# Target attention on one core: the last round's third tile is spread by VectorE, its denominators follow the products, and its last value tile arrives in three loads

**Profile.** How to read it: one execution, slowest core, us unless ns; L and a number is a source line. 1 busy time by engine, 2 the same in 40 slices (tenths; PEclk the granted TensorE clock), 3 DMA queues, 4 the chain that set the end, 5 groups by cost and what they waited for, 6 DMA issues and landing times.

```text
span 513.9 us, 16839 instructions
## 1 busy us (share of the span) xinstructions
PE 359.1 (70%) x7251; PEld 334.3 (65%) x7251; DVE 432.5 (84%) x309; ACT 72.7 (14%) x311; POOL 311.2 (61%) x168
## 2 busy tenths in 40 slices
PE   1937659496776949679496776939668494756845
PEld 0837548495766939668495766939668494756834
DVE  0899999988988988888988888988888988888860
ACT  2221111111011110111111011110111111011011
POOL 3476665756665665665656665665665656665652
PEclk9996576756566575665757566575665758576678
DMA  8999999999999999999999999999999999999991
GB/s 327 392 428 427 425 417 423 431 423 426 429 425 424 431 429 423 426 430 424 425 429 430 423 427 430 420 429 429 427 422 431 428 422 428 430 427 420 428 423 67
DMA packets 23361, 212.71 MB, mean 414 GB/s; under 512 B 4656, under 2 KB 6832, under 8 KB 6960
## 3 DMA queue, kind: packets, MB, share of 16 engines
q1 hardware_dynamic: 20736, 211.77, 97.8%
q10 hardware_dynamic: 2608, 0.69, 0.6%
HBM read 211.93 MB, written 0.52 MB: 413 GB/s over the span
## 4 chain that ended last, share of the span: by engine, by line
DMA 69%; PE 16%; issue 6%; DVE 4%; POOL 2%; ACT 1%; POOLq 1%; SPq 0%; ACTq 0%; DVEq 0%
DMA value<-in_r_item_values 68%; PE cross L447 11%; PE mask_ps L413 3%; POOL spread L185 2%; DVE dots L248 2%; DVE key L243 2%; DMA wi_sb<-in_L_rec_W_item 1%; POOLq L44 1%; PE query L393 0%; PE mixed_ps L456 0%; PE out_ps L468 0%; PE denom_ps L463 0%; ACT target_t L293 0%; PE cross L402 0%; SPq L146 0%
## 5 line engine op out<-in xcount | busy, mean ns | idle before, releaser
L447 PE MATMUL cross<-value,spread 128*32 128x64 f32 x6400 | 183.2, 305 | 129.8 <-issue 68.8
L447 PEld LDWEIGHTS cross<-value,spread 128*32 128x32 f32 x6400 | 168.8, 168 | 135.1 <-issue 133.8
L248 DVE TENSOR_REDUCE dots<-key 128x50 f32<-128x3200 f32 x64 | 223.1, 3486 | 2.2
L243 DVE TENSOR_TENSOR key<-key,query 128x2432 f32<-128x2432 f32 x64 | 171.8, 2685 | 53.9 <-DMA key<-in_r_item_keys 40.3
L185 POOL TENSOR_TENSOR spread<-weights,own 128x1600 f32<-128x1600 f32 x64 | 184.4, 2881 | 47.1 <-ACT weights L337 47.1
L175 POOL TENSOR_TENSOR key<-key,query_sb 128x768 f32<-128x768 f32 x64 | 116.3, 1819 | 145.5 <-DMA key<-in_r_item_keys 136.6
L413 PE MATMUL mask_ps<-mask_f,place 128*128 128x50 f32 x512 | 110.2, 410 | 3.7 <-issue 2.3
L413 PEld LDWEIGHTS mask_ps<-mask_f,place 128*128 128x128 f32 x512 | 107.5, 323 | 6.5 <-issue 6.4
L363 ACT COPY crossed<-cross 128x64 f32<-128x64 f32 x64 | 13.5, 212 | 282.9 <-PE cross L447 282.9
L393 PE MATMUL query<-w_query,target_rep 64*128 64x64 f32 x128 | 28.7, 363 | 4.5 <-ACT target_rep L298 3.0
L393 PEld LDWEIGHTS query<-w_query,target_rep 64*128 64x128 f32 x128 | 23.7, 260 | 9.9 <-issue 5.3
(11 more groups left out here) (32 smaller groups left out, 75.0 us busy)
## 6 DMA issues: line engine op xcount, KB each, us to landing
key<-in_r_item_keys SPq DMA_DIRECT2D x64, 1600.0 KB, 24.3
value<-in_r_item_values SPq DMA_DIRECT2D x64, 1600.0 KB, 27.3
mask_raw<-in_r_mask SPq DMA_DIRECT2D x1, 1500.0 KB, 18.0
out<-out_sb ACTq DMA_DIRECT2D x16, 32.0 KB, 8.0
target_sb<-in_r_target_key SPq DMA_DIRECT2D x1, 384.0 KB, 11.6
target_sb<-in_r_target_key ACTq DMA_DIRECT2D x1, 128.0 KB, 7.9
mask_raw<-in_r_mask SPq DMA_DIRECT2D x1, 100.0 KB, 7.9
wt_sb<-in_L_rec_W_target ACTq DMA_DIRECT2D x1, 16.0 KB, 6.9
```

Of the source, the lines that this page charges most:

```text
L243: nc.vector.tensor_tensor(key_sb[j][:, PI:, :], key_sb[j][:, PI:, :], q.unsqueeze(1).to_broadcast([P, LI - PI, D]), ALU.mult).then_inc(mul ...
L248: nc.vector.tensor_reduce(out=dots[:, k, h * LI:(h + 1) * LI], in_=key_sb[j][:, :, :], axis=AX.X, op=ALU.add).then_inc(summed, 1)
L447: last = nc.tensor.matmul(cross[j % 2][q:q + TB, 0:D], spread[:, j, i, :], value_sb[j][:, i * D:(i + 1) * D], start=(i < COLS), stop=(i >= ...
```

**Old kernel.**

| what | value |
|---|---|
| time, median of 3 runs | 515.51 us (515.44 to 515.68) |
| time of the profiled execution | 515.65 us |
| its span in the trace | 513.9 us |
| busy share of the span: PE, DVE, POOL, ACT | 70%, 84%, 61%, 14% |
| DMA over the span | 414 GB/s; 67 GB/s in the last fortieth |
| chain that ended last: transfers of the value tiles | 68% of the span |
| VectorE's multiply of 128 x 2432 elements (L243), mean of 64 | 2685 ns |
| last round, second tile: pause of TensorE inside its products, ended by no releaser | 1.21 us, to 501.63 us |
| last round: end of the fold behind the second tile (L456, begun at 502.22 us) | 502.52 us |
| last round: first and second exponential of the second pair of tiles begin | 498.32 and 498.65 us |
| the last fold (L456), the last copy (L345), the projection (L468), the division (L353) begin | 510.53, 510.87, 511.18, 511.65 us |

**Task.**

```python
# target_key (2048, 64), item_keys and item_values (2048, 200, 64), mask (2048, 200), W_* (64, 64)
scaler = jnp.float32(D) ** 0.5
q = target_key @ W_target.T
k = jnp.einsum('bld,ed->ble', item_keys, W_item)
v = jnp.einsum('bld,ed->ble', item_values, W_value)
scores = jnp.einsum('bd,bld->bl', q, k) / scaler
scores = scores + -100000000.0 * (1.0 - mask.astype(scores.dtype))
w = jax.nn.softmax(scores, axis=1)
return jnp.einsum('bl,bld->bd', w, v)
```

**Change tried.** In the last round alone: VectorE, instead of GpSimd, spreads the weights of the third tile, and TensorE waits for it by a semaphore of its own. GpSimd spreads the fourth tile and the sums. The matmul of the denominators goes from ahead of the third tile's products to behind the fourth tile's. The last value tile is loaded by three transfers, of 24, 16 and 10 of its 50 items, and TensorE waits for each piece ahead of the first product that reads it.

```diff
--- before.py
+++ after.py
@@ -22,6 +22,8 @@
     LEAD = 3
 
     PI = 12
+
+    PIECES = [(0, 24), (24, 40), (40, 50)]
 
     COLS = 4
     SQ = 32
@@ -91,6 +93,7 @@
 
         keys_in = [sem(f"keys_in{j}") for j in range(RT)]
         values_in = [sem(f"values_in{j}") for j in range(RT)]
+        pieces_in = [sem(f"pieces_in{n}") for n in range(len(PIECES))]
         mask_in, mask_rest_in, weights_in, wv_in, target_in, target_rest_in = (
             sem("mask_in"), sem("mask_rest_in"), sem("weights_in"), sem("wv_in"), sem("target_in"),
             sem("target_rest_in"))
@@ -110,6 +113,8 @@
             sem("masked"), sem("peaked"), sem("turned"), sem("grouped"), sem("shift_ready"))
         exps_ready = sem("exps_ready")
         spread_ready, sums_spread = sem("spread_ready"), sem("sums_spread")
+
+        vector_spread = sem("vector_spread")
         denom_ready, recip_ready = sem("denom_ready"), sem("recip_ready")
         cross_ready, cross_copied, picked = sem("cross_ready"), sem("cross_copied"), sem("picked")
         mixed_copied, out_ready, out_stored = sem("mixed_copied"), sem("out_ready"), sem("out_stored")
@@ -143,7 +148,12 @@
 
                     if not first:
                         sp.wait_ge(cross_ready, RT * (r - 1) + j + 1)
-                    sp.dma_start(value_sb[j][:, :], values_v[RT * r + j]).then_inc(values_in[j], 16)
+                    if left == 0 and j == RT - 1:
+                        for n, (i0, i1) in enumerate(PIECES):
+                            sp.dma_start(value_sb[j][:, i0 * D:i1 * D],
+                                         values_v[RT * r + j, :, i0 * D:i1 * D]).then_inc(pieces_in[n], 16)
+                    else:
+                        sp.dma_start(value_sb[j][:, :], values_v[RT * r + j]).then_inc(values_in[j], 16)
 
             load_keys(0, 0, True)
             sp.dma_start(mask_raw[:, 0, :], mask_v[:, 0, :]).then_inc(mask_in, 16)
@@ -185,6 +195,10 @@
                 nc.gpsimd.tensor_tensor(
                     spread[:, j, :, :], weights[:, k, h, :].unsqueeze(2).to_broadcast([P, LI, TB]),
                     own[:, :].unsqueeze(1).to_broadcast([P, LI, TB]), ALU.mult).then_inc(spread_ready, 1)
+                spread_sums(r, j, first)
+
+            def spread_sums(r, j, first):
+                k, h = j // ST, j % ST
                 if h == ST - 1:
                     if not first:
                         pool.wait_ge(denom_ready, r)
@@ -202,7 +216,7 @@
                 spread_weights(r, 1, first)
                 if left:
                     multiply(r + 1, 0)
-                spread_weights(r, 2, first)
+                    spread_weights(r, 2, first)
                 if left:
                     multiply(r + 1, 1)
                 spread_weights(r, 3, first)
@@ -274,6 +288,12 @@
                                         ).then_inc(shift_ready, 1)
 
             rounds(dve, body)
+
+            dve.wait_ge(exps_ready, RT * ROUNDS - 1)
+            dve.wait_ge(cross_ready, RT * (ROUNDS - 1) - 1)
+            nc.vector.tensor_tensor(
+                spread[:, RT - 2, :, :], weights[:, GR - 1, 0, :].unsqueeze(2).to_broadcast([P, LI, TB]),
+                own[:, :].unsqueeze(1).to_broadcast([P, LI, TB]), ALU.mult).then_inc(vector_spread, 1)
             invert(ROUNDS - 1)
 
         @block.scalar
@@ -436,13 +456,23 @@
             pe.wait_ge(fold_ready, 1)
             pe.wait_ge(ones_set, 1)
 
-            def cross_products(r, j, first):
+            def cross_products(r, j, first, left):
                 tile = RT * r + j
-                pe.wait_ge(spread_ready, tile + 1)
-                pe.wait_ge(values_in[j], 16 * (r + 1))
+                if left == 0 and j == RT - 2:
+                    pe.wait_ge(vector_spread, 1)
+                elif left == 0 and j == RT - 1:
+                    pe.wait_ge(spread_ready, tile)
+                else:
+                    pe.wait_ge(spread_ready, tile + 1)
+                if not (left == 0 and j == RT - 1):
+                    pe.wait_ge(values_in[j], 16 * (r + 1))
                 if not (first and j < 2):
                     pe.wait_ge(cross_copied, tile - 1)
                 for i in range(LI):
+                    if left == 0 and j == RT - 1:
+                        for n, (i0, i1) in enumerate(PIECES):
+                            if i == i0:
+                                pe.wait_ge(pieces_in[n], 16)
                     q = i % COLS * TB
                     last = nc.tensor.matmul(cross[j % 2][q:q + TB, 0:D], spread[:, j, i, :],
                                             value_sb[j][:, i * D:(i + 1) * D], start=(i < COLS),
@@ -469,9 +499,11 @@
 
             def body(r, first, left):
                 for j in range(RT):
-                    if j == 2:
+                    if j == 2 and left:
                         denominators(r, first)
-                    cross_products(r, j, first)
+                    cross_products(r, j, first, left)
+                    if j == RT - 1 and not left:
+                        denominators(r, first)
                     if j == 0 and left:
                         make_query(r + 1, 1, False)
                     elif j == 1 and left:
```

**Outcome.** The kernel now needs 0.5% less time.

The changed kernel took 513.08 us (median of 7 runs, 512.68 to 514.87) against 515.51 us before: 2.43 us less, ratio 0.995 with an interval of 0.9938 to 0.9962. The profiled execution took 512.68 us with a span of 510.9 us, 3.0 us under the span before; it is the shortest of the seven, so its trace shows the change at its best.

What follows compares the result with a forecast made beforehand. Value and key transfers set the pace until about 500 us, then the last round's chain through GpSimd. Products ending 3.6 us earlier, less 0.4 us for denominators and 0.2 us for smaller packets, gave 512.5 us (511.9 to 514.0 us).

Steps and rivals of the forecast that it cites:

- Its third tile: Last round: products start near 502.55 us rather than 505.16 us and take 1.69 us at full clock, ending near 504.3 us.
- the products end 3.6 us earlier: End of the last round: the fourth tile's products finish at 506.6 us instead of 510.2 us.
- 0.4 us for the denominators: End of the last round: denominators, now ahead of the last two folds, give back about 0.4 us of the gain.
- smaller packets: Last value tile's load in pieces: 0.2 us taken off the 3.2 us gain for smaller packets.
- VectorE's spread (done near 500.7 us): Last round, third tile: can start from about 498.85 us, takes an estimated 1.8 us, done near 500.7 us.
- the landing of the value tile: Last round: the third value tile lands at 502.4 us, so its products start near 502.55 us.
- GpSimd's spread ends near 502.3 or near 504 us: Last round, fourth tile: ends near 502.3 us, or near 504 us if VectorE and GpSimd hinder each other; early enough.
- The fourth tile's end: Last round: last piece lands at 506.2 us, then a fifth of the products, 0.35 us, gives 506.6 us.
- The clock: TensorE, last round: half clock (3.0 us a tile) gives about 514.2 us; with two more 1.2 us pauses, about 515.6 us.

**Why the prediction was right in its sum and wrong in what earned it.**

**The main cause.** Of the three edits, the place of the denominators made the kernel faster. Moved alone into the kernel before, it gave 513.38 us against 515.88 us beside it (ratio 0.996, interval 0.9946 to 0.9973), where the whole change gave 513.08 us against 515.51 us (0.995, 0.9938 to 0.9962). Before, TensorE was free at 502.52 us, the third value tile had landed at 502.4 us, and the third tile's weights were spread at about 501.7 us (498.82 us plus one spread of 2.88 us). It stood still only because the matmul of the denominators was next in its order and waited for sums that GpSimd spreads behind the fourth tile, at 504.50 us. Nothing in the products reads the denominators; the last division does.

**The sum held, in part by misses that cancel.** The prediction said 512.5 us, 511.9 to 514.0 us, 3.0 us less than before; measured were 513.08 us, 2.43 us less, and 2.97 us less in the profiled execution (512.68 against 515.65 us), the shortest of seven. Its third tile was to start near 502.55 us, started at 502.74 us, and took 1.65 us where 1.69 us were set. But it had the products end 3.6 us earlier, and ScalarE's copy behind them began 3.07 us earlier (507.20 against 510.27 us). It then took off 0.4 us for the denominators and 0.2 us for smaller packets: the denominators cost 0.06 us, and a cost of smaller packets does not show, as it took 16.1 us from the first issue to the last landing with three pieces and 16.2 us with one load. That the profiled execution comes within 0.1 us of the forecast gain is luck.

**What earned it was put down wrongly.** The prediction described the end before the change rightly, as a wait for GpSimd's two spreads, the sums and the denominators behind them. But it then worked out the new start of the third tile from VectorE's spread (done near 500.7 us) and the landing of the value tile (502.4 us), and put the move of the denominators down only as a cost of 0.4 us. It never asked which of the two edits freed the third tile. VectorE's spread did not: the first of GpSimd's two spreads had ended at 501.7 us before, ahead of TensorE's last fold. With VectorE's spread undone and the rest kept, the kernel took 513.06 us (ratio 0.9949 to the kernel before, against 0.995 with it). With VectorE's spread kept and the denominators put back, it took 514.41 us (ratio 0.9985, interval 0.9971 to 0.9999, clear of the whole change's): TensorE waited 0.90 us for the sums instead of 2.32 us.

**The two engines do hinder each other.** The prediction left open whether GpSimd's spread ends near 502.3 or near 504 us. It ended at 503.54 us: begun 0.37 us behind VectorE's, it took 4.20 us instead of 2.88 us. The extra 1.32 us is close to the 1.45 us in which the two overlapped (499.34 to 500.79 us). The Trainium skill, in "SBUF — State Buffer", section "SBUF: two separate sides", says that a VectorE operation with two SBUF inputs and a GpSimd operation that reads SBUF share a port, and that the one that starts second stands still until the first has finished; the trace agrees, to within 0.13 us. It cost nothing, as TensorE asked for the fourth tile at 504.55 us.

**The fourth tile's end was set by something else.** It was forecast at 506.6 us, 0.4 us behind the last piece, and came at about 507.2 us. TensorE had stopped after 18 of 100 records, from 505.07 to 505.74 us: at the tenth of 50 items, while the first piece has 24, so it waited for no value. With nine matmuls added at the start of the program, the pause inside the second tile came 18 records earlier, after 79 instead of 97. The pauses thus belong to TensorE's instruction stream. From the one to the other it is 127 records of matmuls (3 + 2 + 2 + 100 + 2 + 18), each with a weight load, so 254 instructions. The traces show what they wait for. A transfer of about 16 KB on the queue of instructions ends 1.2 to 1.4 us before the end of each of the ten pauses inside a tile's products in the last rounds of the seven kernels that were profiled; for this one it ran from 503.55 to 504.56 us. Where TensorE came to the same place later, as in the changed kernel with the last value tile in one load and in the kernel before with the denominators alone moved, it did not pause. No run changed these transfers alone, so the cause is read from their times and from the shift by 18 records. The Trainium skill, in "Runtime: NRT & Kernel Launch", section "Instruction fetch mechanics", says that an engine is refilled with instructions in blocks of 256 and that crossing a boundary is mostly hidden; the distance of 254 fits the block, and the pauses of 0.67 to 2.05 us are not hidden here.

**So the pieces bought almost nothing.** With one load instead of three the kernel took 513.13 us, against 513.08 us (ratios to the kernel before 0.9952 and 0.995). The fourth tile then waited for the whole load, to 505.76 us, and ran 1.65 us without a pause; with the pieces it began early, and paused until 505.74 us.

**The denominators gave back less than set.** The prediction took 0.4 us for them behind the products. From the copy of the last product to the division it was 1.44 us instead of 1.38 us: 0.06 us, as TensorE does that matmul while ScalarE copies.

**The clock was the real risk, and its part in the gain is open.** Before, the clock fell to 0.50 at 506 us, amid the products, behind a pause of 1.21 us and the wait of 2.32 us, and the two tiles took 2.30 and 2.47 us. The prediction assumed that products without idle time ahead of them keep it up, and in the changed kernel's profile it stayed at 1.00 to the end. The runs do not bear out that idle time decides it. With the denominators alone moved, TensorE idled 1.78 us inside the second tile and 1.62 us ahead of the fourth, and the last two tiles took 1.65 and 1.66 us at 1.00. In the one execution with the nine matmuls added the clock stood at 0.50 through the third tile, the two tiles took 1.5 us longer, and that run took 514.28 us. This is the size of the spread of the changed kernel's own runs (512.68 to 514.87 us), but in those the clock of the last round was not looked at one by one, so that it makes the spread is only argued. How much of the 2.43 us is the clock's, and whether the change had a part in that, is not shown. The place of the denominators counts without it: with the clock at 1.00 through the last two tiles in both (the third took 1.65 us in each), the profiled execution with the denominators put back took 514.16 us and that of the changed kernel 512.68 us.

**What to carry to other kernels.**

When an in-order engine idles, ask which instruction at its head is waiting, and whether what stands behind it needs that result at all: here one small matmul, whose result only the last division needs, held back the third tile's products, which were ready, and the fourth's behind them. Before giving a spread or copy to a second engine, compare the end of the first one's work with the time at which its reader is free; a row of the timeline (498.82 us plus 2.88 us, against 502.52 us) would have shown that there was nothing to gain for the third tile. And test the parts of a change one by one, since a sum that comes out right does not tell which of them paid.

**What the runs showed of the hardware that was not expected.**

- TensorE pauses at fixed places of its instruction stream in this unrolled last round, some 254 instructions apart, for 0.67 to 2.05 us; nine more matmuls (18 records) moved such a place by 18 records. Each of the pauses ended 1.2 to 1.4 us behind a transfer of about 16 KB on the queue of instructions.
- A GpSimd spread of 128 x 1600 elements took 4.20 us instead of 2.88 us, in each of the kernels where VectorE's spread, with both inputs in SBUF, had begun up to 0.4 us ahead of it. GpSimd's multiply beside VectorE's multiply from PSUM (L243 of the kernel before) kept its 1.82 us.
- The same products of one tile took 1.65 us or 2.99 us by the granted clock; which of the two the last round got differed between kernels whose work ahead was the same but for nine small matmuls (one execution of each). Idle times of 1.78 and 1.62 us ahead of the products left it at 1.00 in one kernel; 1.21 and 2.32 us stood ahead of its fall in another.
